# Decoder layer, cross attention: values projected with 256 moving columns for two pairs of heads, output weights loaded and split at the end

### Which function is being tuned?

```python
def _L0_xattn_ref(q, kv, Wq, Wk, Wv, Wo, bo):
    ...
    scale = HEAD_DIM ** (-0.5)
    qh = (q @ Wq).reshape(B, N, NUM_HEADS, HEAD_DIM).transpose(0, 2, 1, 3)
    kh = (kv @ Wk).reshape(B, M, NUM_HEADS, HEAD_DIM).transpose(0, 2, 1, 3)
    vh = (kv @ Wv).reshape(B, M, NUM_HEADS, HEAD_DIM).transpose(0, 2, 1, 3)
    scores = jnp.einsum('bhnd,bhmd->bhnm', qh, kh) * scale
    attn = jax.nn.softmax(scores, axis=-1)
    out = jnp.einsum('bhnm,bhmd->bhnd', attn, vh)
    out = out.transpose(0, 2, 1, 3).reshape(B, N, INNER)
    return out @ Wo + bo
```

### What was edited?

The values are projected for two pairs of heads by one job: the context block is held still and 256 columns of the value weights move past it, where 128 did. A job covers two key blocks where it covered four, and the values of a batch (four jobs) serve two units, so that a group of four units shares its two sets. The order of the jobs is a table of 20 for a group in place of 5 for each unit. The value weights and output weights get tensors and loads of their own; the output weights are loaded once the last scores are done and split on GpSimd within the last half unit, where before each pair's slice was split in that pair. Some tensors of the expert stage change places. The diff, cut to its core:

```diff
-QKV_X = (KC + 2) * P
-WPAIR = QKV_X + C
+QK_X = (KC + 1) * P
+PAIRS_V = 2
+VGROUPS = PAIRS // PAIRS_V
+VC = PAIRS_V * P
+GUNITS = B * PAIRS_V
 CTX_PIECE = B * M // NT
-JOBS = 5
...
-        wraw = sb("wraw", [P, 2, WPAIR], F32)
+        wraw = sb("wraw", [P, 2, QK_X], F32)
+        wv_raw = sb("wv_raw", [P, 2, VC], F32)
...
+        wx_h = sx("wx_h", [P, QK_X], F32R)
+        wx_l = sx("wx_l", [P, QK_X], F32R)
+        wv_h = sx("wv_h", [P, VC], F32R)
+        wv_l = sx("wv_l", [P, VC], F32R)
+        after = ExitStack()
+        wo_raw = sb("wo_raw", [P, PAIRS, C], F32, after)
+        wo_h = sb("wo_h", [P, PAIRS, C], F32R, after)
+        wo_l = sb("wo_l", [P, PAIRS, C], F32R, after)
+        after.close()
...
-        v_hl = sx("v_hl", [P, B, KB, 2, 2, XD], F32R)
+        v_hl = sx("v_hl", [P, B, KB, 2 * PAIRS_V, 2, XD], F32R)
...
-        wo_h = sx("wo_h", [P, PAIRS, C], F32R)
-        wo_l = sx("wo_l", [P, PAIRS, C], F32R)
...
+        FIRST_JOBS = ("k0 0", "k0 1", "q0", "k1 0", "v0 0", "v0 1", "k1 1", "v0 2", "v0 3")
+        GROUP_JOBS = ("v1 0", "v1 1", "q1", "v1 2", "k2 0", "k2 1", "v1 3", "q2", "k3 0", "k3 1",
+                      "q3", "k4 0", "k4 1", "q4", "v2 0", "v2 1", "v2 2", "v2 3", "k5 0", "k5 1")
...
+            sp.wait_ge(sx_ps, 2 * UNITS_X * QB)
+            for i in range(PAIRS // 2):
+                sp.dma_start(wo_raw[:, 2 * i:2 * i + 2], ins["wo"][:, 2 * i:2 * i + 2]).then_inc(wo_in[i], 16)
...
+            def split_wo(i):
+                two = slice(2 * i, 2 * i + 2)
+                split(wo_h[:, two], wo_l[:, two], wo_raw[:, two], end_base, (wo_ok, 1), [(wo_in[i], 16)])
+                pool.wait_ge(wo_ok, i + 1)
...
+                split_wk(pair + 1, 1, base, [(wx_in, pair * 16 + 32), (misc_ps, place(g, "v1 0"))])
+                for a in range(2):
+                    split_v(g * 2 + 1, place(g, f"v1 {a}"), 1, a, base)
+                double_q(u + 1, 1)
+                add_o(u * 2, 0, u)
+                split_wq(pair + 1, 1, base, [(misc_ps, place(g, "q1") + 1)])
+                split_v(g * 2 + 1, place(g, "v1 2"), 1, 2, base)
+                add_o(u * 2 + 1, 1, u)
+                split_v(g * 2 + 1, place(g, "v1 3"), 1, 3, base)
+                double_q(u + 2, 0)
...
+                add_o(u * 2 + 6, 0, u + 3)
+                if last:
+                    for i in range(PAIRS // 2):
+                        split_wo(i)
+                else:
+                    split_v(g * 2 + 2, place(g, "v2 3"), 0, 3, base)
+                add_o(u * 2 + 7, 1, u + 3)
...
+                if (du, h) == (0, 0):
+                    if kb in (1, 3):
+                        copy_v(place(g, f"v1 {kb // 2}"), g * 8 + 4 + kb // 2, kb // 2)
+                    if kb in (5, 7):
+                        high_q(place(g, "q1"), 1, (kb // 2 - 2,))
+                if (du, h) == (0, 1):
+                    if kb == 1:
+                        copy_v(place(g, "v1 2"), g * 8 + 6, 2)
+                    if kb == 3:
+                        high_k(place(g, "k2 0"), 0, 0)
...
+                if (du, h) == (1, 0):
+                    if kb == 1:
+                        copy_v(place(g, "v1 3"), g * 8 + 7, 3)
+                    if kb in (3, 5):
+                        high_q(place(g, "q2"), 0, (kb // 2 - 1,))
...
+                if (du, h) == (2, 1) and not last:
+                    if kb == 1:
+                        high_k(place(g, "k4 0"), 0, 0)
+                    if kb == 3:
+                        high_k(place(g, "k4 1"), 0, 1)
+                    if kb in (5, 7):
+                        high_q(place(g, "q4"), 0, (kb // 2 - 2,))
...
+            copy_v(place(None, "v0 0"), 0, 0)
             exp_x(0, 0, 2)
-            high_k(1, 1, 1)
+            copy_v(place(None, "v0 1"), 1, 1)
+            high_k(place(None, "k1 1"), 1, 1)
             exp_x(0, 0, 3)
-            copy_v(0, 1)
-            with act.Fori(0, PAIRS - 1) as p:
-                for b in range(B):
+            for a in range(2, 4):
+                copy_v(place(None, f"v0 {a}"), a, a)
...
+                if (du, h) == (0, 0) and kb in (6, 7):
+                    low_q(g, "q1", 1, (kb - 6,))
...
+                if (du, h) == (1, 0) and kb in (4, 5):
+                    low_q(g, "q2", 0, (kb - 4,))
...
-            def v_job(unit, pair, b, a):
-                begin(place(unit, f"v{a}"))
-                pe.wait_ge(wv_ok, pair + 1)
-                wv = pair_cols(KC + 1)
-                for t in range(4):
-                    src = slice(b * M + (4 * a + t) * P, b * M + (4 * a + t + 1) * P)
-                    mm = three_products(pe, banks[:, MISC, t * P:(t + 1) * P],
-                                        [(ctx_h[:, src], ctx_l[:, src], wx_h[:, wv], wx_l[:, wv])])
+            def v_job(job, vgroup, b, a):
+                begin(job)
+                pe.wait_ge(wv_ok, vgroup + 1)
+                for t in range(2):
+                    src = slice(b * M + (2 * a + t) * P, b * M + (2 * a + t + 1) * P)
+                    mm = three_products(pe, banks[:, MISC, t * VC:(t + 1) * VC],
+                                        [(ctx_h[:, src], ctx_l[:, src], wv_h[:], wv_l[:])])
                 mm.then_inc(misc_ps, 1)
...
+            def job(g, du, h, i, last):
+                pair = g * PAIRS_V
+                if (du, h) == (0, 0):
+                    if i < 2:
+                        v_job(place(g, f"v1 {i}"), g, 1, i)
+                    else:
+                        q_job(place(g, "q1"), pair, 1)
+                if (du, h) == (0, 1):
+                    if i == 0:
+                        v_job(place(g, "v1 2"), g, 1, 2)
+                    else:
+                        k_job(place(g, f"k2 {i - 1}"), pair + 1, 0, i - 1)
+                if (du, h) == (1, 0):
+                    if i == 0:
+                        v_job(place(g, "v1 3"), g, 1, 3)
+                    if i == 1:
+                        q_job(place(g, "q2"), pair + 1, 0)
+                if (du, h) == (1, 1) and i < 2:
+                    k_job(place(g, f"k3 {i}"), pair + 1, 1, i)
+                if (du, h) == (2, 0) and i == 0:
+                    q_job(place(g, "q3"), pair + 1, 1)
+                if (du, h) == (2, 1) and not last:
+                    if i < 2:
+                        k_job(place(g, f"k4 {i}"), pair + 2, 0, i)
+                    else:
+                        q_job(place(g, "q4"), pair + 2, 0)
+                if (du, h) == (3, 0) and not last:
+                    v_job(place(g, f"v2 {i}"), g + 1, 0, i)
+                if (du, h) == (3, 1) and not last:
+                    if i == 0:
+                        v_job(place(g, "v2 3"), g + 1, 0, 3)
+                    else:
+                        k_job(place(g, f"k5 {i - 1}"), pair + 2, 1, i - 1)
...
+                if not last or du != 3:
+                    score(head + 2, unit + 1, nb, h, 0, q_job_no=place(g, f"q{du + 1}"))
+                weigh_x(head, g, du, h, 6)
+                weigh_x(head, g, du, h, 7)
```

More of the change, by code:

```diff
@@ L215, in mk_decoder @@
         bo_in = sem("bo_in")
+        wv_in = sem("wv_in")
+        wo_in = [sem(f"wo_in{i}") for i in range(PAIRS // 2)]
         wo_ok = sem("wo_ok")
@@ L339, in ahead, with place, halves @@
             return b * TILES + t + 2 if t + 2 < TILES else (b + 1) % B * TILES + t + 2 - TILES
[L342 to L355, removed]
+        FIRST_JOBS = ("k0 0", "k0 1", "q0", "k1 0", "v0 0", "v0 1", "k1 1", "v0 2", "v0 3")
+        GROUP_JOBS = ("v1 0", "v1 1", "q1", "v1 2", "k2 0", "k2 1", "v1 3", "q2", "k3 0", "k3 1",
+                      "q3", "k4 0", "k4 1", "q4", "v2 0", "v2 1", "v2 2", "v2 3", "k5 0", "k5 1")
+        HALVES = {"k": 2, "q": 4, "v": 0}
+        def place(group, name):
+            if group is None:
+                return FIRST_JOBS.index(name)
+            return group * len(GROUP_JOBS) + len(FIRST_JOBS) + GROUP_JOBS.index(name)
+        def halves(group, name):
+            if group is None:
+                return sum(HALVES[n[0]] for n in FIRST_JOBS[:FIRST_JOBS.index(name)])
+            return group * sum(HALVES[n[0]] for n in GROUP_JOBS) + sum(HALVES[n[0]] for n in FIRST_JOBS) \
+                + sum(HALVES[n[0]] for n in GROUP_JOBS[:GROUP_JOBS.index(name)])
         block = ctx.enter_context(nc.Block())
@@ L491, in split, with split_w, split_wk, split_wq @@
                 pool.tensor_tensor(l_out, raw, h_out.bitcast(F32), ALU.subtract).then_inc(*ready)
[L493 to L497, removed]
+            def split_w(slot, base, blocks, ready, waits):
                 cols = slice(blocks[0] * P, blocks[1] * P)
[L499 to L507, removed]
+                split(wx_h[:, cols], wx_l[:, cols], wraw[:, slot, cols], base, (ready, 1), waits)
+            WQ, WK = (0, KC), (KC, KC + 1)
+            def split_wk(pair, slot, base, waits):
+                split_w(slot, base, WK, wk_ok, waits)
+                pool.wait_ge(wk_ok, pair + 1)
+            def split_wq(pair, slot, base, waits):
```

(159 more changed lines are left out.)

175 lines of the change are left out of this document (101 added, 74 removed).

### What does the profiler show before the change?

The page is one execution under the profiler, slowest core; times in us unless marked ns, Lnnn a source line. Parts: engine busy times, 40 slices in busy tenths (PEclk is TensorE's granted clock), DMA queues, the critical chain, the costliest instruction groups (busy, mean ns, idle before and its releaser), DMA issues.

```text
span 996.3 us, 16470 instructions
## 1 busy us (share of the span) xinstructions
PE 923.7 (93%) x4996; PEld 737.0 (74%) x4996; DVE 690.2 (69%) x1023; ACT 616.2 (62%) x1156; POOL 344.7 (35%) x423
## 2 busy tenths in 40 slices
PE   3499895899999999999999999888899999999997
PEld 3378784787878877788787777686677777777775
DVE  6457676788888888888888887457655555555554
ACT  2476673899889899898988998644222222222222
POOL 4244341242424323333333222362334344333340
PEclk9699997999999999999999999899999999999999
DMA  4000000000000000000000000200111111111111
GB/s 149 0 2 1 0 0 0 16 18 0 16 1 0 16 0 16 0 16 0 0 0 0 0 0 1 66 4 29 48 33 46 47 47 47 45 34 47 47 32 43
DMA packets 10778, 21.62 MB, mean 22 GB/s; under 512 B 2465, under 2 KB 5153, under 8 KB 10530
## 3 DMA queue, kind: packets, MB, share of 16 engines
q1 hardware_dynamic: 10754, 21.32, 7.1%
HBM read 20.27 MB, written 1.05 MB: 21 GB/s over the span
## 4 chain that ended last, share of the span: by engine, by line
PE 64%; DVE 15%; issue 11%; ACT 8%; POOL 1%; DVEq 0%; ACTq 0%; POOLq 0%
PE banks L1742 8%; PE banks L1740 8%; PE banks L1741 8%; PE banks L1504 6%; DVE nmax L1144 4%; PE banks L1515 3%; DVE pT_l L1150 3%; PE banks L1700 3%; PE banks L1516 3%; PE banks L1701 3%; PE banks L1702 3%; PE banks L1397 3%; PE banks L1494 3%; PE banks L1495 3%; DVE k_st L1139 2%
## 5 line engine op out<-in xcount | busy, mean ns | idle before, releaser
L1150 DVE TENSOR_TENSOR pT_l<-banks,pT_h 128x512 fp32r<-128x512 f32 x256 | 168.1, 686 | 60.1 <-ACT pT_h L764 55.8
L1144 DVE TENSOR_REDUCE nmax<-banks 128x1 f32<-128x1024 f32 x128 | 156.7, 1224 | 9.4 <-PE banks L1495 3.4
L1504 PEld LDWEIGHTS banks<-ident,probs 128*128 128x128 f32 x1024 | 121.3, 140 | 46.4 <-DVE pT_l L1150 22.1
L1504 PE MATMUL banks<-ident,probs 128*128 128x128 f32 x1024 | 149.9, 274 | 5.1 <-DVE pT_l L1150 2.6
L764 ACT ACTIVATE pT_h<-banks 128x512 fp32r<-128x512 f32 x256 | 144.6, 596 | 9.3 <-PE banks L1504 4.9
L758 ACT ACTIVATE probs<-banks,nmax 128x1024 f32<-128x1024 f32 x128 | 142.7, 1114 | 6.3 <-DVE nmax L1144 5.2
L1515 PE MATMUL banks<-pT_h,v_hl 128*128 128x512 f32 x256 | 120.5, 471 | 3.5 <-DVE pT_l L1150 3.3
L1740 PE MATMUL banks<-nT_h,wf_h 128*128 128x512 f32 x272 | 118.8, 437 | 1.6 <-DVE hid L1272 1.6
L887 ACT ACTIVATE hid_h<-hid 128x512 fp32r<-128x512 f32 x68 | 43.0, 632 | 123.6 <-DVE hid L1275 111.9
L534 POOL TENSOR_TENSOR o_all<-o_all,o_low 64x512 f32 (+1 forms) x32 | 41.2, 1288 | 205.8 <-ACT o_low L771 205.8
L1742 PE MATMUL banks<-nT_h,wf_l 128*128 128x512 f32 x272 | 107.5, 395 | 0.0
(11 more groups left out here) (238 smaller groups left out, 1972.5 us busy)
## 6 DMA issues: line engine op xcount, KB each, us to landing
wf_raw<-wf_dram SPq DMA_DIRECT2D x34, 384.0 KB, 3.0
wraw<-wx_dram SPq DMA_DIRECT2D x8, 384.0 KB, 3.1
x_sb<-x_dram SPq DMA_DIRECT2D x2, 512.0 KB, 4.1
ctxT<-ctxT_dram SPq DMA_DIRECT2D x1, 1024.0 KB, 6.9
out_dram<-y_out SPq DMA_DIRECT2D x4, 256.0 KB, 2.5
sel<-sel_dram SPq DMA_DIRECT2D x1, 768.0 KB, 6.2
wqkv<-wqkv_dram SPq DMA_DIRECT2D x1, 384.0 KB, 5.7
wp<-wp_dram SPq DMA_DIRECT2D x1, 256.0 KB, 6.0
```

The costliest lines, as they stand in the source:

```text
L1144: dve.tensor_reduce(nmax[:, h * QB + q:h * QB + q + 1], banks[:, S_BANK + 2 * (q % 2):S_BANK + 2 * (q % 2) + 2] .rearrange("p a n -> p (a ...
L1150: dve.tensor_tensor(pT_l[:, kb % 4], banks[:, PT_BANK + kb % 2], pT_h[:, kb % 4].bitcast(F32), ALU.subtract).then_inc(pTl_ok, 1)
L1504: mm = pe.transpose(banks[:, PT_BANK + kb % 2, q * P:(q + 1) * P], probs[:, h, q, kb * P:(kb + 1) * P], ident[:])
```

### How fast was the old version?

| what | value |
| --- | --- |
| median of three runs | 996.62 us |
| profiled execution: its own time, and its span | 998.14 us, 996.3 us |
| TensorE, VectorE, ScalarE, GpSimd busy over the span | 93%, 69%, 62%, 35% |
| busy from 292 to 324 us: TensorE, VectorE, ScalarE, GpSimd | 31.59, 27.39, 29.12, 10.82 us |
| granted TensorE clock from 292 to 324 us | 1.00 of full |
| start of the output's low copy (L771), 32 times | first 200.1 us, last 633.5 us |
| value matmuls, 128x128, on L1740, L1741, L1742 | 128 on each, 273 to 275 ns mean |
| exponential of 128x1024 (L758) | 128 times, 1114 ns mean |
| high copy of turned probabilities (L764) | 256 times, 596 ns mean |
| value copy (L754); value split on GpSimd (L488, L491) | 601 ns; 611 and 1288 ns |

### What was predicted before the run?

The prediction took TensorE to set the pace in the cross attention (busy 31.6 of 32 us). Against 19 us gained stood 30 us of costs, a fifth or more coming back: about 6 us slower, 1003 us, range 991 to 1014.

### What happened to the run time?

Run time went up by 4.2%.

The changed kernel takes 1038.53 us (median of four, 1035.53 to 1038.79), where the kernel before takes 996.27 us beside it: a ratio of 1.0418 with a 95% interval of 1.0391 to 1.0444, or 42 us. The prediction said 1003 us and a range up to 1014.

What follows compares the result with a forecast made beforehand.

Steps and rivals of the forecast that it cites:

- The wait for the late query, 4.6 us in each of four half units: Cross attention: with q1 as third job, TensorE stands about 4.6 us before the scores, four times.
- Its price, 18 us: Cross attention: total cost claimed for TensorE standing about 4.6 us for q1, four times: 18 us.
- The second query, second job of its half unit, 6 us: Cross attention: q2 has about 5.9 us, so TensorE stands 1.6 us, four times, 6 us in all.
- A fifth or more comes back: Cross attention: of 30 us of costs, a fifth or more returns, as other engines have caught up when TensorE goes on.
- 19 us gained by wider value matmuls: Cross attention: 384 value matmuls at 0.11 us become 192 at 0.12, taking 19 us off TensorE's queue.
- The half unit with two key jobs and a query, 1 us above the rest, three times: Cross attention: two key jobs and q4 give ScalarE 1.8 us extra; it becomes the bound, about 1 us, three times.
- Start and end of the stage, 2 and 1 us slower: Cross attention: two more value jobs before the first unit cost about 2 us; splitting output weights at the end about 1.

### Why was the prediction wrong in size, and right in its main mechanism?

The change widens the value matmuls of the cross attention and, to do so, deals out the projection jobs in a new order over groups of four units. (A unit is a pair of heads of one batch, and a half unit is one head of it; the kernel has 32 half units, of 14.25 us each before the change.) The kernel became 42 us slower. **The main cause is the place of two queries in that order.** The scores that end the first half unit of a unit need the next unit's query. With one query as the third job of its half unit, TensorE stands 4.61 us for GpSimd's copy of it, four times, and with another as the second job 1.3 us, four times. With both moved to the first place, and one value job moved on by a half unit to make room, the kernel took 1005.76 us, 36 of the 42 us less by the ratios. With the query and the first value job exchanged in the kernel before, so that the query is third there too, it took 1086.75 us in place of some 998, with 15 waits of 4.6 us. So the late query is enough by itself.

- **The wait for the late query, 4.6 us in each of four half units: right.** It was worked out as the chain from the query's projection through ScalarE, VectorE and GpSimd, less the work that TensorE still had. The trace shows 4.61, 4.61, 4.61 and 4.57 us.
- **Its price, 18 us, was too small: 24 to 28 us.** The half units with it fell by 6.5 to 6.7 us when the query came first (5.9 to 6.5 together with the next half unit, which got the value job that moved), and the first one with the start of the stage by 8.3, a part in which two executions of the same code differed by 3.0 us. What the prediction left out is the clock behind the wait. The granted clock was 0.53 over 3.4 us behind one wait and 0.50 over 5.1 us behind the other three; eight matmuls of 512 columns started 0.43 us apart in place of 0.23, 1.6 us each time, and in those three the turns of the probabilities (matmuls with the identity) took some 0.7 us more. The Trainium skill, "TensorE: Matmul & The Clock Gate", section "Wait — 56ns, not 53.3ns?", gives 426.7 ns between starts at 512 columns for the array at 1.2 GHz; the trace agrees, with 0.43 us.
- **The second query, second job of its half unit, 6 us: right.** The kernel with this query late and the other early was 5 us slower than that with both early; the half units say 1.6 us each. Behind its wait of 1.3 us the granted clock stayed 1.00.
- **"A fifth or more comes back": wrong, and this was no small term.** Of some 30 us of costs it took off 5. In the changed kernel 0.3 to 0.5 us came back of each 6.2 to 6.9 us of wait and slow clock, and in the kernel before with late queries about as much. The engines that catch up during a wait are of use only if they limit what follows, and behind it TensorE did: it was busy in all of the 3.4 us behind the wait, ScalarE in none.
- **19 us gained by wider value matmuls: the step that failed most in its reasoning.** The spacings were right (0.12 us at 256 columns, 0.11 at 128), but each microsecond off TensorE's queue was counted as one off the time, since it was busy 31.6 of 32 us. A busy share near one did not mean that. With half of the value work left out of the kernel before, 21 us of TensorE's queue, it was 9 us faster (6 to 12 by the interval), and each half unit lost 0.2 to 0.3 us of 0.67; a part of it came back as waiting, 6.4 us more for VectorE's low part of the probabilities. The changed kernel's half units that have no value job at all still took 14.3 and 14.55 us. Only where the new order heaps value jobs was TensorE the limit: with products of 128 columns in the new order, and the queries first, the kernel took 16 us more, 9 of them in the half units with two and three such jobs. Most of what the width gives there pays for the heaping, and for that the prediction had only 2 us, at the start.
- **The half unit with two key jobs and a query, 1 us above the rest, three times: right in kind, too small.** It took 16.25 us against 14.25, 6 us in all. ScalarE set its length, as predicted, being busy 14.6 us, but it also stood 1.3 us until the query's projection was done, and the prediction had no such wait. This is read from the trace; no run tried it.
- **Not foreseen: the jump back of a longer loop body.** ScalarE's loop now spans four units, and its first copy behind each of the two jumps came 1.5 and 1.4 us late with nothing to wait for. With that loop written out, in the kernel with the queries first, 4 us were gained, 3.3 of them in the two half units behind the jumps.
- **Start and end of the stage, 2 and 1 us slower: not shown.** With the queries first the start was 2.1 us later. At the end TensorE waited 1.3 us for the last split of the output weights, yet what followed the last half unit took 361.5 us in place of 362.8. The two terms are no larger than the 2 to 3 us by which executions of the same code differ in these parts.

In sum, by ratios to the kernel before: the new order with early queries and narrow products costs 22 us, the width gives 16 back, and the late queries cost 36. The prediction had 6 us for the first (the half units with two key jobs and a query, the start and the end), 19 for the second, and 24, less what comes back, for the third. So it missed by about as much in the order itself as in the queries.

What is left with the queries early, 6 us by the ratio and 7.9 between the spans, is read from the half units alone: 6 us in those with two key jobs and a query, 3 at the jumps and 2 at the start (no more than two executions of the same code differ by there), less 2.3 us in those with three value jobs and about 1 in the others. Only the jumps among these were tried by a run; the rest stays open as to its cause.

### What carries over to other kernels?

When jobs are dealt out anew, write down for each the point where its result is needed and the whole chain up to it, through every engine with what else that engine has queued in between; a job that moves two places later in an in-order queue can cost more than its own length. A wait of several microseconds on TensorE is priced with the slow clock behind it. That an engine is busy for 99% of a stretch does not prove that work taken off it shortens the stretch: leaving out part of that work in one run gives the true exchange rate, here about 0.4 (9 us of 21), and the rate rises where such work is heaped.

### What did the runs show of the hardware?

- A value matmul of 256 columns costs nearly what one of 128 does: 0.12 against 0.11 us between starts, and 0.23 at 512 columns, each with a weight load of its own.
- A TensorE wait of 4.6 us was followed by a granted clock of 0.53 over the next 3.4 us in one place, and of 0.50 over 5.1 us in three; before it the clock was 1.00. Each of the four waits of 1.3 us ahead of the scores was followed by a clock of 1.00.
- A loop's jump back cost ScalarE 1.4 to 1.7 us with a body of four units. With two units in the body, in the kernel before, the half units behind a jump took 14.24 to 14.26 us like the others. The Trainium skill, "Runtime: NRT & Kernel Launch", section "Instruction fetch mechanics", says that a taken branch whose target lies outside the two pages held makes the engine fetch that page before it goes on. The gap of 1.5 us and its going with the jump agree with that; the fetch itself is not seen in these rows.
